# Values of two tiles projected first, logarithms masked a block later, and zero rows written at other times, in a fused graph-attention and expert kernel

## The diff under test

Pieces 0 and 1 are now the values of tiles 0 and 1; their weights are loaded after the first pair of x tiles. Keys and queries become pieces 2 to 25, in widths of 500, 500 and 250 instead of 512, 512 and 226, and values 2 to 9 become pieces 26 to 33. VectorE normalizes tiles 0 and 1, then does the steps for the edge spans, then the other tiles. Six pieces rather than four stand ahead of the counting's blocks. VectorE masks the logarithms of block b - 2 in the middle of block b, where it masked those of b - 1 at its end. Three writes of zero rows go out as soon as the query weights are in, four at blocks 1, 3, 5 and 7, and three after the first two loads of logarithms. The out-degrees are summed in units 12 to 30 instead of 0 to 18, and the loads of counts and logarithms in attention stand in another order.

```diff
@@ -27,7 +27,11 @@
 SLOTS = 8
 WIDE, NOWHERE = 516, 1000000
 SHARES = ((0, 112), (112, P))
-PROJECTED_AT = ((4, 6), (6, 8), (8, 11), (11, 13), (13, 15), (15, 18), (18, 20), (20, 22), (22, 24), (24, 26))
+PROJECTED_AT = ((6, 8), (8, 10), (10, 13), (13, 15), (15, 17), (17, 20), (20, 22), (22, 24), (24, 26), (26, 28))
+QKV_PIECES = ((0, 4 * P), (4 * P, 8 * P), (8 * P, N))
+ZEROED_AT = {0: (0, 1, 2), 1: (3,), 3: (4,), 5: (5,), 7: (6,)}
+ZEROED_LATE = (7, 8, 9)
+OUT_DEGREE_AT = 12
 WINDOW_PARTS = ((0, 7), (7, 14), (14, 20))
 NEG = -1.0e30
 BIG = 10000.0
@@ -265,12 +269,22 @@
             sp.dma_start(raw_idx[:, 0, :], src.rearrange("(q e) -> q e", q=80)).then_inc(S("edges_in"), 16)
             x_rows = x.rearrange("(i p) d -> p i d", p=P)
             sp.dma_start(X[112:P, :, :], x_rows[112:P]).then_inc(S("x_in"), 16)
-            for k in range(5):
+
+            def load_x(k):
+
                 sp.dma_start(X[0:112, 2 * k:2 * k + 2, :], x_rows[0:112, 2 * k:2 * k + 2, :])\
                   .then_inc(count_rows_in[k], 16)
-            for part, done in ((1, S("w_in")), (0, S("wq_in")), (2, S("wq_in"))):
+
+            def load_qkv(part, done):
+
                 sp.dma_start(Wqkv[:, :, part * D:part * D + D],
                              L0_gnn_W[:, part * D:part * D + D].rearrange("(c p) n -> p c n", c=C)).then_inc(done, 16)
+            load_x(0)
+            load_qkv(2, S("w_in"))
+            for k in range(1, 5):
+                load_x(k)
+            load_qkv(1, S("wg_in"))
+            load_qkv(0, S("wq_in"))
 
             def move(dest, source, done):
 
@@ -279,14 +293,16 @@
             sp.dma_start(gate_w[:, :, :], L0_ffn_gate_w.rearrange("(c p) n -> p c n", c=C)).then_inc(S("gate_in"), 16)
 
             sp.wait_ge(S("zero_made"), 1)
-            sp.wait_ge(S("wq_in"), 32)
-
-            def zero_tiles(d, a, z):
-
-                sp.dma_start(d[a * TM:z * TM, :].rearrange("(t p) d -> p t d", p=TM),
+            sp.wait_ge(S("wq_in"), 16)
+
+            def zero_tiles(k):
+
+                a, z = 9 * k, min(9 * k + 9, ZEROED)
+                sp.dma_start(slots0_d[a * TM:z * TM, :].rearrange("(t p) d -> p t d", p=TM),
                              zero_rows.unsqueeze(1).to_broadcast([TM, z - a, WIDE])).then_inc(S("zeros_out"), 16)
             for b in range(T):
-                zero_tiles(slots0_d, 9 * b, min(9 * b + 9, ZEROED))
+                for k in ZEROED_AT.get(b, ()):
+                    zero_tiles(k)
                 sp.wait_ge(S("ct_moved"), 3 * b + 3)
                 move(counts_d[:, b * P:b * P + P].rearrange("(i p) d -> p i d", p=P), stage[b % 2], counts_out[b % 2])
                 sp.wait_ge(S("ln_masked"), b + 1)
@@ -301,6 +317,8 @@
                 sp.wait_ge(done, 16 * T)
             load_logs(0)
             load_logs(1)
+            for k in ZEROED_LATE:
+                zero_tiles(k)
             for done in counts_out:
                 sp.wait_ge(done, 16 * T)
             sp.wait_ge(S("zeros_out"), 16 * T)
@@ -309,19 +327,21 @@
                     if i > 4:
                         sp.wait_ge(S("deg_out_made"), i - 4)
                     move(count_rows[i % 5], counts_d[i * P:i * P + P, :], count_rows_in[i % 5])
-            load_counts_of(range(7))
-            load_logs(2)
+            load_counts_of(range(5))
+            for i in range(2, 5):
+                load_logs(i)
+            load_counts_of((5, 6))
+            load_logs(5)
             load_counts_of((7, 8))
-            load_logs(3)
+            load_logs(6)
             load_counts_of((9,))
-            load_logs(4)
-            load_logs(5)
+            load_logs(7)
+            load_logs(8)
             sp.wait_ge(S("deg_out_made"), T)
             for e in range(E0):
                 sp.dma_start(W3E[:, e, :].rearrange("p (c n) -> p c n", c=2),
                              L0_ffn_w3[e].rearrange("(c p) n -> p c n", c=2)).then_inc(S("w3e_in"), 16)
-            for i in range(6, T):
-                load_logs(i)
+            load_logs(9)
 
             sp.wait_ge(S("s_made"), 6 * UNITS)
             for e in range(E0):
@@ -458,20 +478,27 @@
                 b = bank(5 + n % 3)
                 if n == 0:
                     pe.wait_ge(S("w_in"), 16)
-                    pe.wait_ge(S("xt_moved"), 5)
-                if n == 4:
+                if n < 2:
+                    pe.wait_ge(S("xt_moved"), n + 1)
+                if n == 2:
+                    pe.wait_ge(S("wg_in"), 16)
+                    pe.wait_ge(S("xt_moved"), 4)
+                if n == 6:
+                    pe.wait_ge(S("xt_moved"), 8)
+                if n == 10:
                     pe.wait_ge(S("xt_moved"), T)
-                if n == 12:
-                    pe.wait_ge(S("wq_in"), 32)
+                if n == 14:
+                    pe.wait_ge(S("wq_in"), 16)
                 above_zero(pe, S("qkv_moved"), n - 2)
-                if n < 24:
-                    part, j, (a, z) = 1 - n // 12, n % 4, PIECES[n // 4 % 3]
+                if 2 <= n < 26:
+                    m = n - 2
+                    part, j, (a, z) = 1 - m // 12, m % 4, QKV_PIECES[m // 4 % 3]
                     w = part * D + j * 128
                     for c in range(C):
                         ins = pe.matmul(b[:, 0:z - a], Wqkv[:, c, w:w + 128], XT[:, c, a:z],
                                         start=c == 0, stop=c == C - 1)
                 else:
-                    i = n - 24
+                    i = n if n < 2 else n - 24
                     for c in range(C):
                         ins = pe.matmul(b[0:P, :], XT[:, c, i * P:i * P + P], Wqkv[:, c, 2 * D:3 * D],
                                         start=c == 0, stop=c == C - 1)
@@ -492,11 +519,11 @@
                     pe.wait_ge(S("gen_hot"), g0 + k + 1)
                     count_halves(k, first and k == 0, last and k == GROUP - 1).then_inc(S("gen_free"), 1)
 
-            for i in range(5):
+            for i in range(2):
                 turn_normed(i)
             project(0)
             project(1)
-            for i in range(5, T):
+            for i in range(2, 4):
                 turn_normed(i)
             pe.wait_ge(S("span_step"), 12)
             for k in range(2):
@@ -505,11 +532,21 @@
             ins.then_inc(S("ctl_sums"), 1)
             project(2)
             project(3)
+
+            def rest_ahead():
+
+                for i in range(4, 8):
+                    turn_normed(i)
+                project(4)
+                project(5)
+                for i in range(8, T):
+                    turn_normed(i)
             pe.wait_ge(S("ctl_ready"), 1)
             all_hold = pe.value_load(ctl[0:1, T:T + 1], min_val=0, max_val=1)
 
             with pe.If(all_hold):
                 pe.nop().then_inc(S("slots_free"), SLOTS)
+                rest_ahead()
                 for b in range(T):
                     pieces = list(range(*PROJECTED_AT[b]))
                     for part, (first, last) in enumerate(WINDOW_PARTS):
@@ -518,12 +555,13 @@
                         window_part(b, first, last)
                         if b and part == 1:
                             turn_counts(b - 1)
-                project(26)
+                project(28)
                 turn_counts(T - 1)
-                for n in range(27, 32):
+                for n in range(29, 32):
                     project(n)
             with pe.Else():
                 pe.nop().then_inc(S("gen_free"), GROUP)
+                rest_ahead()
 
                 def general_block(b):
                     for w in range(ET // GEN_WIN):
@@ -538,7 +576,7 @@
                 general_block(0)
                 with pe.Fori(1, T) as b:
                     general_block(b)
-                for n in range(4, 32):
+                for n in range(6, 32):
                     project(n)
             pe.end_ifs()
 
@@ -767,7 +805,7 @@
                                     start=c == 0, stop=c == C - 1)
                 ins.then_inc(S("hg_made"), 1)
 
-            pe.wait_ge(S("wg_in"), 16)
+            pe.wait_ge(S("wg_in"), 32)
 
 
             def turn_unit(i):
@@ -921,25 +959,36 @@
 
                 b = bank(5 + n % 3)
                 act.wait_ge(S("qkv_made"), n + 1)
-                if n < 24:
-                    part, j, (a, z) = 1 - n // 12, n % 4, PIECES[n // 4 % 3]
+                if 2 <= n < 26:
+                    m = n - 2
+                    part, j, (a, z) = 1 - m // 12, m % 4, QKV_PIECES[m // 4 % 3]
                     act.activation((KT if part else QT)[:, j, a:z], b[:, 0:z - a], ACT.Copy,
                                    scale=1.0 if part else DH ** -0.5).then_inc(S("qkv_moved"), 1)
                 else:
-                    act.activation(XN[:, n - 24, :], b[0:P, :], ACT.Copy).then_inc(S("qkv_moved"), 1)
-
-            for i in range(5):
+                    act.activation(XN[:, n if n < 2 else n - 24, :], b[0:P, :], ACT.Copy).then_inc(S("qkv_moved"), 1)
+
+            for i in range(2):
```

(48 more changed lines are left out.)

## The program it belongs to

```python
def layer0(x, src, dst, W):                 # the first graph layer, 8 heads of 64
    q, k, v = jnp.split(_layernorm(x) @ W, [512, 1024], axis=-1)
    q = (q * 64 ** -0.5).reshape(n, 8, 64); k, v = k.reshape(n, 8, 64), v.reshape(n, 8, 64)
    aw = jnp.einsum('ehf,ehf->eh', q[src], k[dst])
    e = jnp.exp(aw - segment_max(aw, src)[src])
    alpha = e / segment_sum(e, src)[src]
    return segment_sum(alpha[:, :, None] * v[dst], src).reshape(n, 512)

x = x + layer0(x, src, dst, L0_gnn_W)
x = x + top2_of_8_experts(_layernorm(x))    # rows sorted to experts through slots in DRAM
x = x + degree_scaled_graph_layer(_layernorm(x))   # uses the same edge counts and the out-degrees
x = x + best_of_6_experts(_layernorm(x))
```

## Where the time went without the edit

| | us |
|---|---|
| time, median of 3 runs | 954.28 (951.76 to 955.78) |
| profiled execution, its own time | 952.07 |
| its span in the trace | 950.3 |
| TensorE matmul busy | 850.3 (89%) |
| VectorE busy | 572.2 (60%) |
| ScalarE busy | 368.4 (39%) |
| mean granted TensorE clock | 0.948 of full speed |

### Profiler output for the unedited kernel

The page is one execution under the profiler, slowest core; times in us unless marked ns, Lnnn a source line. Parts: engine busy times, 40 slices in busy tenths (PEclk is TensorE's granted clock), DMA queues, the critical chain, the costliest instruction groups (busy, mean ns, idle before and its releaser), DMA issues.

```text
span 950.3 us, 15973 instructions
## 1 busy us (share of the span) xinstructions
PE 850.3 (89%) x5064; PEld 570.6 (60%) x5064; DVE 572.2 (60%) x1871; ACT 368.4 (39%) x674; POOL 221.2 (23%) x425
## 2 busy tenths in 40 slices
PE   5989988989999999999998289999929999983996
PEld 2455554447777777777776167777604444863664
DVE  7588888338887787677765235555534407775121
ACT  1233433436666566666664033434300011341331
POOL 5000000000021012101212412222236503683443
PEclk9999999999999999999999589999968999975999
DMA  9239999982131116111006635553123432164450
GB/s 248 101 95 261 275 244 257 264 198 82 42 90 43 35 36 215 44 34 50 23 21 198 237 110 174 170 171 103 65 77 91 115 115 85 46 233 106 144 182 27
DMA packets 86980, 121.27 MB, mean 128 GB/s; under 512 B 40270, under 2 KB 49646, under 8 KB 86638
## 3 DMA queue, kind: packets, MB, share of 16 engines
q1 hardware_dynamic: 73293, 102.08, 38.3%
q0 software_dynamic: 13600, 18.11, 6.6%
HBM read 65.78 MB, written 57.08 MB: 129 GB/s over the span
## 4 chain that ended last, share of the span: by engine, by line
PE 73%; DVE 9%; issue 5%; DMA 4%; ACT 4%; POOL 3%; SPq 1%; DVEq 0%; POOLq 0%; ACTq 0%
PE ps L677 18%; PE ps L570 10%; PE ps L599 10%; PE ps L741 9%; PE ps L581 8%; PE ps L471 5%; PE ps L684 4%; PE ps L766 3%; DVE R_B L1491 2%; PE ps L428 2%; DVE R_A L1589 1%; ACT R_A L905 1%; DVE R_B L1490 1%; ACT R_B L910 1%; PE ps L636 1%
## 5 line engine op out<-in xcount | busy, mean ns | idle before, releaser
L677 PE MATMUL ps<-R_B,R_A 128*128 x612 | 186.0, 446 | 3.2 <-ACT R_A L1131 1.3
L677 PEld LDWEIGHTS ps<-R_B,R_A 128*128 128x128 f32 x612 | 111.8, 194 | 35.0 <-issue 24.8
L976 ACT ACTIVATE R_A<-R_A,neg_max 125x1250 f32<-125x1250 f32 x80 | 106.6, 1333 | 57.7 <-DVE neg_max L1589 56.2
L1589 DVE CUSTOM_DVE_ANT_0 R_A<-ps,R_B,neg_max 125x417 f32<-125x417 f32 (+1 forms) x160 | 97.7, 649 | 27.9 <-PE ps L570 27.9
L570 PE MATMUL ps<-R_B 64*125 64x417 f32 (+1 forms) x480 | 106.5, 544 | 2.6 <-ACT XN L929 1.5
L599 PEld LDWEIGHTS ps<-R_W,XN 125*64 125x64 f32 x1600 | 85.3, 136 | 23.9 <-issue 23.8
L581 PE MATMUL ps<-ident,R_A 125*125 125x125 f32 x800 | 98.6, 278 | 0.0
L581 PEld LDWEIGHTS ps<-ident,R_A 125*125 125x125 f32 x800 | 94.9, 188 | 1.5 <-DVE R_W L1596 0.7
L599 PE MATMUL ps<-R_W,XN 125*64 125x125 f32 x1600 | 94.7, 272 | 0.8 <-DVE counted L1643 0.8
L983 ACT ACTIVATE R_W<-ps 125x500 f32<-125x500 f32 x120 | 66.1, 585 | 51.0 <-PE ps L581 50.7
L1589 DVE CUSTOM_DVE_ANT_0 R_A<-ps,R_B 125x417 f32<-125x417 f32 x80 | 44.2, 591 | 56.3 <-PE ps L570 35.7
(11 more groups left out here) (238 smaller groups left out, 1135.3 us busy)
## 6 DMA issues: line engine op xcount, KB each, us to landing
slots_d<-R_B SPq DMA_DIRECT2D x9, 2322.0 KB, 13.5
R_B<-in_L_ffn_w_dram SPq DMA_DIRECT2D x28, 512.0 KB, 6.2
R_A<-slots_d SPq DMA_DIRECT2D x27, 256.0 KB, 2.8
slots_d<-R_A SPq DMA_DIRECT2D x27, 256.0 KB, 2.4
counts_d<-R_A SPq DMA_DIRECT2D x10, 546.9 KB
logs_d<-R_B SPq DMA_DIRECT2D x10, 546.9 KB
R_B<-logs_d SPq DMA_DIRECT2D x10, 546.9 KB
R_B<-counts_d SPq DMA_DIRECT2D x10, 546.9 KB
```

The lines of the kernel that those rows point to most:

```text
L677: ins = pe.matmul(bank(b, TM, width), lhs[:, c * TM:c * TM + TM], flat[:, bass.ds(e * (n * width) + c * width, width)], start=c == 0, stop ...
L976: act.activation(SC[u % 2][h], SC[u % 2][h], ACT.Exp, bias=neg_max[:, 2 * (u % 2) + h:2 * (u % 2) + h + 1], scale=-1.0, accum_out=den[:, 2 ...
L1589: dve.tensor_tensor_reduce(SC[u % 2][h][:, a:z], bank(2 * h + g % 2, P, z - a), LNB[i % 2][:, a:z], -1.0, least if t else 3.0e38, ALU.add, ...
```

## Timing with the edit

Run time went down by 1.5%.

The changed kernel took 938.59 us in the median (935.75 to 939.92), the kernel before 953.02 us beside it: a ratio of 0.9845, 95% interval 0.9827 to 0.9864. The profiled execution took 939.32 us, its span is 937.6 us.

What follows compares the result with a forecast made beforehand. Until attention at about 200 us, TensorE's order of windows and projections was taken to set the time, held up by VectorE and finally the DMA queue; 2 + 5 + 9 = 16 us off gave 938 us, range 931 to 946.

Steps and rivals of the forecast that it cites:

- an earlier start of the projections: Start of the kernel: value weights moved up begin projections 4 us earlier, half taken back by later normalizing; 2 us won.
- masking the logarithms a block later: Counting blocks: most of VectorE's 19.4 us of waits for logarithms goes, but TensorE then limits; 5 us won.
- a tail without a backlog of stores: End of counting, last count moves to first logarithm load: 24 us becomes 15 us, without store backlog and with two fewer projections.
- TensorE then becomes the limit: Counting blocks after the mask move: TensorE, idle 8.7 us in two stretches, caps the gain at 5 us.
- VectorE's later normalizing: Start of the kernel: it takes back half of the 4 us by which projections begin earlier, leaving 2 us.
- The slower outcome that was named: Zero writes delay attention's first logarithms or counts, and VectorE stalls on eight slots: 8 us lost, about 962 us; slower 0.02.

## Afterwards

### Why the prediction came out at the right time though its terms missed

The prediction was 938 us (931 to 946), as a sum of 2 us from an earlier start of the projections, 5 us from masking the logarithms a block later, and 9 us from a tail without a backlog of stores. Measured was 938.59 us. Told by place in the traces, the first window came 4.0 us later where 2 us earlier was forecast, the blocks took 11.1 us less where 5 was, and the tail 7.9 us less where 9 was. The sum was near because the misses of 6 us at the start and 6 us in the blocks cancelled: that is luck.

**The main cause is the place of the mask, and the zero writes that let it pay.** In the kernel before, VectorE masked the logarithms of a block at the end of the next one's one-hot tiles and waited there for the chain of that block: last window, turn, three moves and the logarithm on ScalarE. It stood 19.4 us in ten such waits. With the mask put back alone the kernel took 948.7 us, 10.1 us more, and its blocks took 128.1 us from first to last window instead of 117.1, with the DMA queue nearly as light as in the changed kernel. So the masks are worth 11 us of the blocks, where 5 were predicted.

**The step that failed there** was to price the masks by TensorE's idle time, with "TensorE then becomes the limit". The prediction counted 8.7 us of idle time in two stretches. But TensorE also lost time while it counted as busy. Seven window matmuls whose one-hot tiles are ready take 1.41 us; where they had to follow VectorE tile by tile they took 3.07 us, as here in the kernel before, at a granted clock of 1.00:

```profile
78.38 3.07 PE L428 MATMUL ps<-R_B 125*125 125x418 bf16 x7 [0.60 <-DVE R_B L1491]
81.29 3.60 PE L471 MATMUL ps<-XT,R_W 128*128 128x512 f32 x8
84.73 1.41 PE L428 MATMUL ps<-R_B 125*125 125x418 bf16 x7
```

Seven such groups took 3.07 to 3.29 us, some of them at a lower clock, and from 78.3 to 81.3 us TensorE counted as busy for 2.56 of 3.00 us. In the changed kernel no unbroken group of seven took more than 2.56 us. The price should have been read from VectorE: its waits go, and what is left is its busy time, 28.6 of 30 us. In the changed kernel's chain two masks of neighbouring blocks start 12.1 us apart (78.91 and 90.98 us), where in the kernel before they start 13.7 us apart (75.76 and 89.46 us). TensorE is the limit only for part of the way: from 105.87 to 124.52 us the changed kernel's chain lies on it, and two blocks there take 26.4 us together (masks at 103.05 and 129.40 us).

What the clock adds is not shown. While VectorE stalled, TensorE's granted clock was 0.94, 0.92 and 0.97 in three stretches of 30 us, and it is 1.00 in all four stretches from 60 to 180 us of the changed kernel. But in the changed kernel with the old start it was 0.94 in two of the four, and the blocks still took 117.7 us.

**The tail was not held by the stores.** The prediction read 24 us from the last moves of counts to the first load of logarithms, with 8.8 us of landing, and took 9 us off for a queue without backlog. The chain of waits does run through the queue there, but TensorE had 17.3 us of projections and one more in the same stretch and stood only 1.05 us. What shortened the tail by 7.9 us is mostly that two projections of 3.4 us each had moved ahead of the windows. With the old start but the new masks and zero writes, the tail took 30.7 us against 31.8 before, and with the zero writes moved alone, on another chip, it took 30.7 us too: only 1.1 us are the stores'.

**The start** was put at 2 us, and there a term was left out: the two projections were taken off the tail but not added ahead of the windows. The projections do begin 5.1 us earlier (13.43 instead of 18.50 us), but seven instead of five now stand ahead of the first window, 6.9 us more, and 2.2 us are lost besides, close to the 2 us forecast for VectorE's later normalizing. So the first window starts 4.0 us later, and the 6.9 us come back in the tail: 2.9 us net. With the old start put back the last scores of the first unit start 3.1 us later and the kernel took 940.3 us, 1.7 us more, which is within the scatter of the runs. And this gain needs the others: with masks and zero writes both put back and the new start kept, the kernel took 954.2 us beside 952.9 us of the kernel before.

**The zero writes** were expected to help by themselves. In the first trace of the kernel before TensorE waited only 1 us for the logarithms, so little was to be had there; yet they are what keeps the gain of the masks. With one zero write per block again the kernel took 948.3 us: the blocks were as fast, but a queue at 269 to 291 GB/s had not caught up, and TensorE stood 9.6 us at the end. On two other chips, moving the masks alone gained nothing (ratio 0.9996 and 0.9993), as TensorE stood 15.7 and 16.9 us there: the gain in the blocks was there each time (117.7 us from first to last window), and it was turned whole into a wait at the end. Moving the zero writes alone gained 5.3 us on the second chip; the whole change gained 20 us on the third (959.5 to 939.4 us).

The slower outcome that was named, late logarithms from the three late zero writes and VectorE stalled on its slots, did not come. VectorE does stall once, 9.3 us ahead of the first window, but the units of attention found their logarithms in time: TensorE's rank matmul of the first tile came 14.9 us earlier (267.97 to 253.08 us), that of the eighth still 15.3 us earlier (488.54 to 473.25 us).

What stays open: moving the zero writes alone gained 5.3 us on the second chip. Two single traces, of that kernel there and of the kernel before on the third chip, differ by 5.7 us where attention's second scores start: 1.9 us by the end of the windows, at a lower clock in the kernel before, 1.5 us of waiting for logarithms, and 2.2 us of slower matmuls behind that wait. How much of this is the chip and how much the zero writes is not shown. The order of loads and the later out-degrees, and the new widths of the pieces, were never run alone. And of the 14.9 us at the start of attention the two profiled executions keep 12.7 at the end; no run was made for that.

### What to carry to other kernels

Where an engine waits in the middle of its program order for the end of a chain of its own making, as VectorE did here, try giving it that work one round later; price it by what the waiting engine then does without a stop, and not by the idle time of the engine that it feeds: matmuls that follow their tiles one by one can count as busy (3.07 us for 1.41 us of work). When work moves from one place to another, write it into the sum at both. Before taking a DMA wait on the chain for a cost, look at what the busiest engine does in that stretch: here 17 us of matmuls hid it. And when the compute of a stage is sped up, work out the bytes per round against the rate that the queue has shown (3.6 MB in 12.1 us are 300 GB/s, and the full queue moved 251 to 291): here bulk writes that had cost 1 us of waiting brought 9.6 us of it against the 11 us gained in the blocks, and on two other chips the whole gain went that way.

### What the runs showed of the hardware

- TensorE's clock was lower after waits of some microseconds, and that made the wait dearer. Behind a wait of 9.62 us the scores' matmuls took up to 1054 ns, where the fastest took 507 ns; the two fit the levels of 1.2 and 2.4 GHz. From the last scores to the next ones it took 7.7 us instead of 5.8. Behind waits of 3.60, 15.65 and 16.93 us the same four scores took 2.26 us as well, behind waits of 1.05 and 1.89 us 1.47 us, and behind one of 1.52 us 1.77 us. The Trainium skill, "TensorE: Matmul & The Clock Gate", Part 1, says that the gate lets through either half of the pulses or all of them; the two durations agree with that.
- A busy TensorE is not a TensorE at its pace. At a granted clock of 1.00, seven matmuls that waited for their tiles one by one took 3.07 us, of which most counted as busy, and seven whose tiles were ready took 1.41 us.
- The queue's rate differed with what was in it. From 30 to 40 us of the changed kernel the zero writes, rows of 2064 bytes, moved 381 GB/s by themselves; with the stores of counts and logarithms, rows of 500 bytes, between them it was 251 to 258 GB/s at a full queue (60 to 180 us of before), and 269 to 291 GB/s with the zero writes put back. The Trainium skill, "DMA: Bandwidth & Descriptors", Specifications, puts the smallest transfer for full rate at 512 bytes; the rates lie on the side that it says, but no run changed the row length alone.
- The queue differed between chips. For the same 212 to 214 GB/s of the changed kernel the DMA engines were busy 0.76 of the time in one trace and 0.89 in the other, but 0.94 and 0.95 with the zero rows alone. The kernel before took 953 us in one place and 959 in two others, the changed kernel 938.6 and 939.4 us: with less waiting it was also the steadier one.
